# A five-layer tower in float32: later x blocks and parameters on the GpSimd queue, and a joint centring of the last two pieces

## Chip, cores and metric

The kernel runs on all 8 cores of one Trainium2 chip. Each core does 256 of the 2048 rows and keeps to itself. The time is the device time of the slowest core, in microseconds; the time before is the median of 3 runs.

## What is computed

```python
linear_out = x @ linear_w + linear_b                 # x is 2048 x 1024, all weights 1024 x 1024
deep_out = silu(x @ deep1_w + deep1_b)
deep_out = silu(deep_out @ deep2_w + deep2_b)
cross_term = x * (x @ cross_w.T) + cross_b
cross_out = cross_term @ proj_w + proj_b
combined = concatenate([linear_out, deep_out, cross_out], axis=-1)
combined = (combined - bn_mean) * rsqrt(bn_var + BN_EPS) * bn_gamma + bn_beta
out = silu(combined @ out_w + out_b)                 # out_w is 3072 x 1024
mu = mean(out, axis=-1, keepdims=True)
var = mean(square(out - mu), axis=-1, keepdims=True)
out = (out - mu) * rsqrt(var + LN_EPS) * ln_gamma + ln_beta
```

## The kernel before

Every float32 operand is split in two: a high part that is rounded (a copy on ScalarE) and a low part, the rest (a subtraction on VectorE). A product is three terms, high times high, high times low and low times high. The five layers hold features on the partitions and rows as columns; the last product (`z`) has rows on the partitions, in two row tiles.

The weights come as a stream of chunks of 128x1024 (512 KB) that SyncE loads into a ring of six (`w_raw`). ScalarE writes the high part of a chunk and VectorE the low part (`w_hi` and `w_ready` count the splits), and TensorE uses them in order. `bank` is PSUM, eight banks of 512 columns.

**The head.** The first layer (deep1) has no time to wait for whole chunks. Its eight chunks come in 17 pieces, listed in `LEAD`: chunk 0 in three (256, 256 and 512 columns), each later chunk in two halves of 512 (256 KB each). A piece of chunk 2, say, holds weights for x block 2 (first half) or 3 (second half). A split of piece i is the i-th count of `w_ready`, and `split_count(c)` is the number of splits when chunk c is whole: 3, 5, 7, 9 and 11 for chunks 0 to 4. Even chunks hold features 0 to 511 of two x blocks, odd ones features 512 to 1023 of the same two. So the first half of chunk 4 is the first piece to need x block 4, and the first half of chunk 6 the first to need block 6. For chunks 0 to 5 TensorE does the high steps of a piece (L299) and then its low steps (L304); for chunks 6 and 7 it goes feature by feature, low step first, and waits for `w_ready` of the whole piece.

x comes as eight blocks of 128x256 (128 KB each). SyncE loads blocks 0 and 1 between its first pieces. GpSimd issues the rest, two by two: 2 and 3 once the first x block is split, 4 and 5 once chunk 0 is, 6 and 7 once chunk 1 is (L691). Right behind them, with no wait, it issues the parameters (`prm`, 68 KB: biases and batch norm, L692). It then waits for them and works out the batch-norm scale and shift in nine small operations (L700 to L709). After chunk 7 is used it loads three broadcast rows for the epilogue (L713 to L715). ScalarE and VectorE split each x block just ahead of the first piece that needs it (L426, L529). ScalarE's first reading of `prm` is the silu of tile 0 (L486).

**The middle.** From L368 and L372 on, TensorE works on tiles of eight steps each; ScalarE copies the low half of a bank (L459), VectorE adds the other (L560), and both split the next chunks between. Tile t + 8 uses the bank of tile t again.

**The tail.** The last 6 steps of the second row tile are ordered by piece, so that its three pieces (512, 256 and 256 columns, in banks 2, 4 and 5) end one after the other. ScalarE applies the silu in PSUM (L521), VectorE collects statistics (L632, L637), centres each piece and multiplies by `ln_gamma` (L642), and finishes it with `rstd` from GpSimd and `ln_beta` (L651). SyncE stores each finished piece. `y_centred` counts the centring operations, one for row tile 0 and three for row tile 1.

Of the kernel before, what the change touches and what calls it, by code (L numbers as in the profile page):

```python
# [17 lines left out]
ROWS, D = 2048, 1024  # L18
# [31 lines left out]
Z_PIECES = ((0, 0, 512, 0), (0, 512, 1024, 1), (1, 0, 512, 2), (1, 512, 768, 4), (1, 768, 1024, 5))  # L50
# [30 lines left out]
def split_count(c):  # L81

    return sum(piece[0] <= c for piece in LEAD) + max(c + 1 - K, 0)


def rec_tower(nc, x_t, stream, params, rows, out):
    ctx = ExitStack()
    with ctx:  # L88
        def sb(name, shape, dt=F32):
            return ctx.enter_context(nc.sbuf_tensor(name, shape, dt))  # L90

        def sem(name):
            return ctx.enter_context(nc.semaphore(name))
# [21 lines left out]
        y = sb("y", [P, RT, D])  # L115
        out_bias = sb("out_bias", [P, D])
        ln_gamma = sb("ln_gamma", [P, D])
# [10 lines left out]
        mv = sb("mv", [P, RT, 2])  # L128
        rstd = sb("rstd", [P, RT])
        bank = ctx.enter_context(nc.psum_tensor("bank", [P, 8, N], F32))  # L130
# [12 lines left out]
        w_ready = sem("w_ready")  # L143
# [19 lines left out]
        y_centred = sem("y_centred")  # L163
# [6 lines left out]
        def z_out(piece):  # L170
            r, lo, hi, b = piece
            return bank[:, b, 0:hi - lo]
# [85 lines left out]
        @block.sync  # L258
        def _(sp):
            def load_x(i):  # L260
                lo, hi = X_PIECES[i]
                if lo > 1:
                    return
                sp.dma_start(x_raw[:, lo:hi, :], x_t[lo:hi].rearrange("k p r -> p k r")).then_inc(x_loaded[i], 16)  # L264

            def lead_source(i):

                c, lo, hi = LEAD[i]
                if c % 2:
                    pair = stream[WIDE + lo // (2 * P):WIDE + hi // (2 * P), :, c // 2 * 2 * P:(c // 2 + 1) * 2 * P]  # L270
                    return pair.rearrange("m p n -> p m n")
                return stream[c // 2, :, lo:hi]

            def lead_target(i):

                return lead(w_raw, i).rearrange("p (m n) -> p m n", n=2 * P) if LEAD[i][0] % 2 else lead(w_raw, i)

            for i, (c, _, _) in enumerate(LEAD):
                for piece in x_with(i):
                    load_x(piece)  # L280
                if c >= RAW:
                    sp.wait_ge(w_ready, split_count(c - RAW))
                sp.dma_start(lead_target(i), lead_source(i)).then_inc(lead_loaded[i], 16)  # L283
            for c in range(K, CHUNKS):

                sp.wait_ge(w_ready, split_count(c - RAW))
                sp.dma_start(w_raw[:, c % RAW, :], stream[c]).then_inc(w_loaded[c % RAW], 16)
            for i, (r, lo, hi) in enumerate(STORES):

                sp.wait_ge(y_final, i + 1)  # L290
                sp.dma_start(out[r * P:(r + 1) * P, lo:hi], y[:, r, lo:hi]).then_inc(y_stored, 16)
            sp.wait_ge(y_stored, 16 * len(STORES))
# [3 lines left out]
        def _(pe):  # L296
# [29 lines left out]
            for i, piece in enumerate(LEAD):  # L326
                c, _, upto = piece
                if c >= OUTER:
                    continue
                steps = sorted(lead_steps(piece))  # L330
                pe.wait_ge(w_hi, i + 1)
                pe.wait_ge(x_ready, x_piece_of(steps[-1][0]) + 1)
                for k, m in steps:
                    w, _ = first_tile(k, m)
                    hi_step(m, w, x_split, k)
                pe.wait_ge(w_ready, i + 1)
                for k, m in steps:
                    _, w = first_tile(k, m)
                    last = lo_step(m, w, x_split, k)
                if upto == D:  # L340
                    last.then_inc(chunk_done, 1)
# [183 lines left out]
        def _(dve):  # L525
# [108 lines left out]
            def centre(r):  # L634

                dve.wait_ge(stats_ready, D // Q * (r + 1))
                nc.vector.bn_aggr(mv[:, r, :], stats[:, r, :, :].rearrange("p h s -> p (h s)")).then_inc(mv_ready, 1)  # L637
                dve.wait_ge(mv_ready, r + 1)

                parts = [(z_out(p), p[1], p[2]) for p in Z_PIECES if p[0] == 1] if r else [(y[:, 0, :], 0, D)]  # L640
                for part, lo, hi in parts:
                    nc.vector.scalar_tensor_tensor(out=part, in0=part, scalar=mv[:, r, 0:1], in1=ln_gamma[:, lo:hi],  # L642
                                                   op0=ALU.subtract, op1=ALU.mult).then_inc(y_centred, 1)

            def finish(i):

                r, lo, hi = STORES[i]
                part = z_out(Z_PIECES[i]) if r else y[:, r, lo:hi]
                dve.wait_ge(y_centred, i if r else 1)
                dve.wait_ge(rstd_ready, r + 1)  # L650
                nc.vector.scalar_tensor_tensor(out=y[:, r, lo:hi], in0=part, scalar=rstd[:, r:r + 1],  # L651
                                               in1=ln_beta[:, lo:hi], op0=ALU.mult, op1=ALU.add).then_inc(y_final, 1)
# [4 lines left out]
            for i in (0, 1):  # L657
                add_out_bias(i)
                piece_stats(i)
            centre(0)  # L660
            finish(0)
            add_out_bias(2)
            finish(1)
            piece_stats(2)
            for i in (3, 4):
                piece_stats(i)
            centre(1)
            for i in (2, 3, 4):
                finish(i)


        @block.gpsimd
        def _(pool):
            links = [0]

            def link(ins):

                ins.then_inc(pool_chain, 1)
                links[0] += 1
                pool.wait_ge(pool_chain, links[0])  # L680

            for i, (lo, hi) in enumerate(X_PIECES):
                if lo < 2:
                    continue
                if lo == 2:
                    pool.wait_ge(x_ready, 1)
                elif lo % 2 == 0:
                    pool.wait_ge(w_ready, split_count(lo // 2 - 2))  # L690
                pool.dma_start(x_raw[:, lo:hi, :], x_t[lo:hi].rearrange("k p r -> p k r")).then_inc(x_loaded[i], 16)  # L691
            pool.dma_start(prm[:, :], params).then_inc(prm_loaded, 16)  # L692
            link(nc.gpsimd.memset(exps[:, :], -0.5))
            link(nc.gpsimd.memset(bn_eps[:, :], BN_EPS))
            link(nc.gpsimd.memset(ln_eps[:, :], LN_EPS))


            pool.wait_ge(prm_loaded, 16)
            tt = nc.gpsimd.tensor_tensor
            link(tt(scale[:, :], prm[:, VAR:VAR + 3 * K], bn_eps[:, :], ALU.add))  # L700
            link(tt(scale[:, :], scale[:, :], exps[:, :], ALU.pow))
            link(tt(scale[:, :], scale[:, :], prm[:, GAMMA:GAMMA + 3 * K], ALU.mult))
            link(tt(shift[:, 0:K], prm[:, LIN_B:LIN_B + K], prm[:, MEAN:MEAN + K], ALU.subtract))
            link(tt(shift[:, K:2 * K], bn_eps[:, K:2 * K], bn_eps[:, K:2 * K], ALU.subtract))
            link(tt(shift[:, K:2 * K], shift[:, K:2 * K], prm[:, MEAN + K:MEAN + 2 * K], ALU.subtract))
            link(tt(shift[:, 2 * K:3 * K], prm[:, PROJ_B:PROJ_B + K], prm[:, MEAN + 2 * K:MEAN + 3 * K],
                    ALU.subtract))
            link(tt(shift[:, :], shift[:, :], scale[:, :], ALU.mult))
            tt(shift[:, :], shift[:, :], prm[:, BETA:BETA + 3 * K], ALU.add).then_inc(bn_ready, 1)  # L709


            pool.wait_ge(chunk_done, K)
            pool.dma_start(out_bias[:, :], rows[2:3, :].to_broadcast([P, D])).then_inc(ln_loaded, 16)  # L713
            pool.dma_start(ln_gamma[:, :], rows[0:1, :].to_broadcast([P, D])).then_inc(ln_loaded, 16)
            pool.dma_start(ln_beta[:, :], rows[1:2, :].to_broadcast([P, D])).then_inc(ln_loaded, 16)  # L715
            pool.wait_ge(ln_loaded, 48)

            for r in range(RT):

                pool.wait_ge(mv_ready, r + 1)  # L720
                link(tt(rstd[:, r:r + 1], mv[:, r, 1:2], ln_eps[:, :], ALU.add))  # L721
                tt(rstd[:, r:r + 1], rstd[:, r:r + 1], exps[:, 0:1], ALU.pow).then_inc(rstd_ready, 1)
# [43 lines left out]
```

## Time and profile before

| what | value |
|---|---|
| median of 3 runs | 194.84 us (194.71 to 194.9) |
| the profiled execution's own time | 195.3 us |
| span of its slowest core (7) | 193.3 us |
| spans of the other cores | 191.6 to 193.2 us |
| TensorE busy | 184.0 us, 95% of the span |
| VectorE busy | 129.6 us, 67% |
| ScalarE busy | 110.8 us, 57% |
| GpSimd busy | 16.4 us, 8% |
| chain that ended last, by engine | PE 85%, DMA 7%, SyncE's queue 4%, DVE 2%, issue 1%, ACT 1% |

The profile shows one execution. "Busy" of TensorE has modelled ends. The chain is followed back from the last instruction to whatever released each step. In a timeline a bracket at a row's end gives the idle time ahead of the row, and what ended it; "x4" joins four instructions of the same form that follow one another. A span is the time from a core's first to its last instruction; the execution's own time has some 2.0 us more around it.

### The profile page before, as it was taken

Reading aid. Unit: us, or ns where it says so; the run is one execution under the profiler, and the core shown is the slowest. Engines: PE = TensorE matmul, PEld = TensorE weight load, DVE = VectorE, ACT = ScalarE, POOL = GpSimd, SP = SyncE. Lnnn points to the kernel's source line nnn. Section 1 sums busy time; section 2 is a strip of 40 time slices with the busy share of each in tenths; the row PEclk is TensorE's granted clock in tenths of the full one; section 3 lists DMA queues with packets and bytes.
Section 4 is the critical chain, followed back from the end, with each engine's and each line's share of the span. In section 5 each row is a group of like instructions: output and inputs, shape, how many; then the busy total and the mean of one; then the engine's idle time right before and its main releaser. Section 6 shows DMA issues by size and latency. Waiting matters only on the chain.

```text
span 193.3 us, 2704 instructions; the slowest of 8 cores (191.6 to 193.3 us)
## 1 busy us (share of the span) xinstructions
PE 184.0 (95%) x974; PEld 159.0 (82%) x974; DVE 129.6 (67%) x203; ACT 110.8 (57%) x192; POOL 16.4 (8%) x30
## 2 busy tenths in 40 slices
PE   7799899999999999999999999999999999999960
PEld 7688788888888888888888888888888888888850
DVE  1265589769999787789876777844543455363684
ACT  3365589789997866789567656843344333421120
POOL 0260591210000000000000000000000000000310
PEclk9999999999999999999999999999999999999997
DMA  3999999999977967556887676689765670000023
GB/s 33 301 268 299 322 295 277 314 220 218 336 275 237 241 191 213 147 186 204 213 278 204 191 205 175 182 213 298 216 181 187 199 210 3 0 0 0 3 109 109
DMA packets 13309, 37.47 MB, mean 194 GB/s; under 512 B 1440, under 2 KB 4256, under 8 KB 13296
## 3 DMA queue, kind: packets, MB, share of 16 engines
q1 hardware_dynamic: 12544, 34.87, 61.3%
q0 software_dynamic: 752, 2.43, 5.3%
q8 instruction: 8, 0.13, 0.3%
q14 instruction: 5, 0.04, 0.1%
HBM read 36.25 MB, written 1.05 MB: 193 GB/s over the span
## 4 chain that ended last, share of the span: by engine, by line
PE 85%; DMA 7%; SPq 4%; DVE 2%; issue 1%; ACT 1%; DVEq 0%
PE bank L368 30%; PE bank L372 16%; PE bank L385 11%; PE bank L390 11%; PE bank L387 11%; DMA w_raw<-stream 7%; SPq L283 3%; PE bank L299 3%; PE bank L304 1%; DVE y L651 1%; DVE bank L642 1%; SPq L264 0%; ACT w_split L430 0%; DVE stats L632 0%; DVEq L88 0%
## 5 line engine op out<-in xcount | busy, mean ns | idle before, releaser
L542 DVE TENSOR_TENSOR w_split<-w_raw,w_split 128x1024 fp32r<-128x1024 f32 x56 | 68.5, 1224 | 35.3 <-ACT w_split L438 35.2
L438 ACT ACTIVATE w_split<-w_raw 128x1024 fp32r<-128x1024 f32 x56 | 58.8, 1052 | 28.7 <-PE bank L390 28.0
L368 PE MATMUL bank<-x_split,w_split 128*128 128x512 f32 x128 | 32.0, 392 | 0.0
L368 PEld LDWEIGHTS bank<-x_split,w_split 128*128 128x128 f32 x128 | 23.1, 189 | 4.1
L299 PE MATMUL bank<-x_split,w_split 128*128 128x512 f32 x64 | 19.3, 400 | 1.6 <-ACT w_split L430 1.6
L372 PEld LDWEIGHTS bank<-x_split,w_split 128*128 128x128 f32 x128 | 17.5, 190 | 1.2
L372 PE MATMUL bank<-x_split,w_split 128*128 128x256 f32 x128 | 17.8, 282 | 0.0
L534 DVE TENSOR_TENSOR w_split<-w_raw,w_split 128x512 fp32r<-128x512 f32 (+1 forms) x17 | 11.1, 662 | 7.5 <-ACT w_split L430 7.4
L368 PE MATMUL bank<-h_split,w_split 128*128 128x512 f32 x64 | 16.0, 392 | 0.0
L368 PE MATMUL bank<-cross_split,w_split 128*128 128x512 f32 x64 | 16.0, 392 | 0.0
L464 ACT ACTIVATE lows<-bank,shift,scale 128x256 f32<-128x256 f32 x16 | 9.0, 561 | 10.9 <-PE bank L372 10.9
L430 ACT ACTIVATE w_split<-w_raw 128x512 fp32r<-128x512 f32 (+1 forms) x17 | 10.0, 602 | 7.4 <-DMA w_raw<-stream 7.2
L299 PEld LDWEIGHTS bank<-x_split,w_split 128*128 128x128 f32 x64 | 11.1, 188 | 3.8 <-ACT w_split L430 2.1
L721 POOL TENSOR_TENSOR rstd<-mv,ln_eps 128x1 f32<-128x1 f32 x2 | 1.4, 702 | 146.7 <-DVE mv L637 146.7
L387 PE MATMUL bank<-w_split,h_split 128*128 128x512 f32 (+1 forms) x38 | 13.5, 356 | 0.0
L385 PE MATMUL bank<-w_split,h_split 128*128 128x512 f32 (+1 forms) x38 | 13.5, 356 | 0.0
L368 PEld LDWEIGHTS bank<-h_split,w_split 128*128 128x128 f32 x64 | 11.5, 189 | 2.1
L368 PEld LDWEIGHTS bank<-cross_split,w_split 128*128 128x128 f32 x64 | 11.5, 189 | 2.1
L390 PE MATMUL bank<-w_split,h_split 128*128 128x512 f32 (+1 forms) x38 | 12.9, 355 | 0.0
L387 PE MATMUL bank<-w_split,deep_norm 128*128 128x512 f32 x32 | 12.5, 389 | 0.0
L385 PE MATMUL bank<-w_split,deep_norm 128*128 128x512 f32 x32 | 12.5, 389 | 0.0
L385 PE MATMUL bank<-w_split,proj_norm 128*128 128x512 f32 x32 | 12.4, 389 | 0.0
(75 smaller groups left out, 276.2 us busy)
## 6 DMA issues: line engine op xcount, KB each, us to landing
w_raw<-stream SPq DMA_DIRECT2D x56, 512.0 KB, 4.9
w_raw<-stream SPq DMA_DIRECT2D x15, 256.0 KB, 11.1
x_raw<-x_t POOLq DMA_DIRECT2D x6, 128.0 KB, 7.6
out<-y SPq DMA_DIRECT2D x3, 256.0 KB, 2.3
out_bias<-rows POOLq DMA_DIRECT2D x1, 512.0 KB, 8.4
ln_gamma<-rows POOLq DMA_DIRECT2D x1, 512.0 KB, 10.7
ln_beta<-rows POOLq DMA_DIRECT2D x1, 512.0 KB, 15.0
x_raw<-x_t SPq DMA_DIRECT2D x2, 128.0 KB, 4.5
```

Of the source, the lines that this page charges most:

```text
L283: sp.dma_start(lead_target(i), lead_source(i)).then_inc(lead_loaded[i], 16)
L299: return nc.tensor.matmul(bank[:, b, :], w, act[:, k, :, :].rearrange("p h r -> p (h r)"), start=k == 0, stop=k == K - 1)
L368: nc.tensor.matmul(bank[:, t % BANKS, :], hi[:, k, :], source[layer][:, k, :, :].rearrange("p h r -> p (h r)"), start=k == 0, stop=False)
L372: last = nc.tensor.matmul(bank[:, t % BANKS, 0:R], lo[:, k, :], source[layer][:, k, 0, :], start=False, stop=k == K - 1)
L385: nc.tensor.matmul(z_out(p), hi, w_hi_part[:, p[1]:p[2]], start=q == first, stop=False, skip_group_check=joins)
L387: nc.tensor.matmul(z_out(p), hi, w_lo_part[:, p[1]:p[2]], start=False, stop=False, skip_group_check=joins)
L390: last = nc.tensor.matmul(z_out(p), lo, w_hi_part[:, p[1]:p[2]], start=False, stop=q in stops or p is WHOLE and q == tail - 1, skip_group_ ...
L430: nc.scalar.activation(lead(w_split[:, :, 0, :], i), lead(w_raw, i), ACT.Copy).then_inc(w_hi, 1)
L438: nc.scalar.activation(w_split[:, c % SPLIT, 0, :], w_raw[:, c % RAW, :], ACT.Copy).then_inc(w_hi, 1)
L464: done = nc.scalar.activation(low, part, ACT.Identity, bias=shift[:, at:at + 1], scale=scale[:, at:at + 1])
L534: nc.vector.tensor_tensor(lead(w_split[:, :, 1, :], i), lead(w_raw, i), lead(w_split[:, :, 0, :], i).bitcast(F32), ALU.subtract).then_inc( ...
L542: nc.vector.tensor_tensor(w_split[:, c % SPLIT, 1, :], w_raw[:, c % RAW, :], w_split[:, c % SPLIT, 0, :].bitcast(F32), ALU.subtract).then_ ...
```

## The change

GpSimd waits longer before two of its issues. x blocks 6 and 7 go once chunk 2 is split (the seventh split; before: chunk 1, the fifth), and the parameters, which had no wait of their own, once chunk 4 is (the eleventh). Blocks 4 and 5 keep their wait. In the tail the two pieces of 256 columns of the second row tile are centred in one operation over banks 4 and 5, so that `y_centred` ends at 3 in place of 4.

```diff
-                parts = [(z_out(p), p[1], p[2]) for p in Z_PIECES if p[0] == 1] if r else [(y[:, 0, :], 0, D)]
-                for part, lo, hi in parts:
-                    nc.vector.scalar_tensor_tensor(out=part, in0=part, scalar=mv[:, r, 0:1], in1=ln_gamma[:, lo:hi],
+                if r:
+                    (_, lo, hi, _), (_, mid, end, _) = Z_PIECES[2:4]
+                    parts = [(z_out(Z_PIECES[2]), ln_gamma[:, lo:hi]),
+                             (bank[:, Z_PIECES[3][3]:Z_PIECES[3][3] + 2, 0:end - mid],
+                              ln_gamma[:, mid:D].rearrange("p (b n) -> p b n", b=2))]
+                else:
+                    parts = [(y[:, 0, :], ln_gamma[:, :])]
+                for part, gamma in parts:
+                    nc.vector.scalar_tensor_tensor(out=part, in0=part, scalar=mv[:, r, 0:1], in1=gamma,
                                                    op0=ALU.subtract, op1=ALU.mult).then_inc(y_centred, 1)
...
-                dve.wait_ge(y_centred, i if r else 1)
+                dve.wait_ge(y_centred, min(i, 3) if r else 1)
...
+            chunk_split = {4: 0, 6: 2}
             for i, (lo, hi) in enumerate(X_PIECES):
                 if lo < 2:
                     continue
                 if lo == 2:
                     pool.wait_ge(x_ready, 1)
-                elif lo % 2 == 0:
-                    pool.wait_ge(w_ready, split_count(lo // 2 - 2))
+                elif lo in chunk_split:
+                    pool.wait_ge(w_ready, split_count(chunk_split[lo]))
                 pool.dma_start(x_raw[:, lo:hi, :], x_t[lo:hi].rearrange("k p r -> p k r")).then_inc(x_loaded[i], 16)
+            pool.wait_ge(w_ready, split_count(4))
             pool.dma_start(prm[:, :], params).then_inc(prm_loaded, 16)
```

GpSimd's queue in the head. The three pairs of x blocks and the parameters, before; a wait in brackets stands ahead of the row that has it:

```order
L691 DMA x_raw<-x_t 128x256 [waits x_ready]
L691 DMA x_raw<-x_t 128x256
L691 DMA x_raw<-x_t 128x256 [waits w_ready]
L691 DMA x_raw<-x_t 128x256
L691 DMA x_raw<-x_t 128x256 [waits w_ready]
L691 DMA x_raw<-x_t 128x256
L692 DMA prm<-params 128x136
L693 MEMSET exps 128x24
```

and of the change:

```order
L699 DMA x_raw<-x_t 128x256 [waits w_ready]
L699 DMA x_raw<-x_t 128x256
L699 DMA x_raw<-x_t 128x256 [waits w_ready]
L699 DMA x_raw<-x_t 128x256
L701 DMA prm<-params 128x136 [waits w_ready]
L702 MEMSET exps 128x24
```

The order is the same; the third pair waits for a later count, and the parameters have a wait of their own.

VectorE at the end of the program, from the second row tile's statistics on:

```order
 L632 BN_STATS stats<-bank 128x6 x4
 L637 BN_AGGR mv<-stats 128x2
-L642 SCALAR_TENSOR_TENSOR bank<-bank,mv,ln_gamma 128x512
-L642 SCALAR_TENSOR_TENSOR bank<-bank,mv,ln_gamma 128x256 x2
-L651 SCALAR_TENSOR_TENSOR y<-bank,rstd,ln_beta 128x512
-L651 SCALAR_TENSOR_TENSOR y<-bank,rstd,ln_beta 128x256 x2
+L649 SCALAR_TENSOR_TENSOR bank<-bank,mv,ln_gamma 128x512
+L649 SCALAR_TENSOR_TENSOR bank<-bank,mv,ln_gamma 128x2x256
+L658 SCALAR_TENSOR_TENSOR y<-bank,rstd,ln_beta 128x512
+L658 SCALAR_TENSOR_TENSOR y<-bank,rstd,ln_beta 128x256 x2
```

Two operations of 256 columns have become one of 2x256; line numbers apart, all else stands where it stood.

## Rows read from the trace of the kernel before

**Rows 1.** Cores: span and mean granted TensorE clock, cores 3 and 7.
```profile
core 3: 193.2 us, clock 0.992
...
core 7: 193.3 us, clock 0.993
```

**Rows 2.** Timeline, core 7, TensorE: start us, us, what, idle before.
```profile
21.73 0.63 PE L304 MATMUL bank<-x_split,w_split 128*128 128x256 f32 x4
22.95 1.19 PE L299 MATMUL bank<-x_split,w_split 128*128 128x512 f32 x4 [0.59 <-ACT w_split L430]
...
25.39 0.75 PE L304 MATMUL bank<-x_split,w_split 128*128 128x256 f32 x5
...
31.51 1.98 PE L368 MATMUL bank<-x_split,w_split 128*128 128x512 f32 x8
```

**Rows 3.** Timeline, core 7, ScalarE, 22 to 30 us.
```profile
22.27 1.32 ACT L430 ACTIVATE w_split<-w_raw 128x512 fp32r<-128x512 f32 x2 [1.97 <-DMA w_raw<-stream]
23.49 0.40 ACT L426 ACTIVATE x_split<-x_raw 128x256 fp32r<-128x256 f32 x1
...
29.64 0.51 ACT L486 ACTIVATE vals<-totals,prm 128x256 f32<-128x256 f32 x1 [0.38 <-DVE totals L560]
```

**Rows 4.** DMA queues, core 7, GpSimd's: packets, MB, share; 16 to 18, 18 to 20 us.
```profile
q0 software_dynamic: 125, 0.35, 52.6%
...
q0 software_dynamic: 60, 0.14, 34.3%
```

**Rows 5.** Timeline, core 7, GpSimd, 12 to 30 us.
```profile
12.04 1.06 POOL L691 DMA_DIRECT2D x_raw<-x_t  x2 [0.55 <-DVE w_split L534]
...
21.33 0.23 POOL L700 TENSOR_TENSOR scale<-prm,bn_eps 128x24 f32<-128x24 f32 x1 [7.24 <-DMA prm<-params]
...
29.44 0.24 POOL L709 TENSOR_TENSOR shift<-shift,prm 128x24 f32<-128x24 f32 x1
```

**Rows 6.** DMA issues, core 7, KB, us to landing: block 6 (12.04), parameters (13.10).
```profile
x_raw<-x_t POOLq DMA_DIRECT2D x1, 128.0 KB, 7.4
...
prm<-params POOLq DMA_DIRECT2D x1, 68.0 KB, 8.1
```

**Rows 7.** Timeline, core 7, VectorE, 10 to 31 us.
```profile
10.31 1.44 DVE L534 TENSOR_TENSOR w_split<-w_raw,w_split 128x512 fp32r<-128x512 f32 x2 [0.18 <-ACT w_split L430]
...
14.38 0.69 DVE L534 TENSOR_TENSOR w_split<-w_raw,w_split 128x512 fp32r<-128x512 f32 x1
...
20.33 0.69 DVE L534 TENSOR_TENSOR w_split<-w_raw,w_split 128x512 fp32r<-128x512 f32 x1 [0.30 <-ACT w_split L430]
...
24.56 0.69 DVE L534 TENSOR_TENSOR w_split<-w_raw,w_split 128x512 fp32r<-128x512 f32 x1
...
30.68 0.41 DVE L560 TENSOR_TENSOR totals<-bank,lows 128x256 f32<-128x256 f32 x1
```

**Rows 8.** Timelines, core 3: TensorE ahead of chunk 6, VectorE's splits 7 to 9.
```profile
24.99 0.91 PE L304 MATMUL bank<-x_split,w_split 128*128 128x256 f32 x5
...
15.09 1.89 DVE L534 TENSOR_TENSOR w_split<-w_raw,w_split 128x512 fp32r<-128x512 f32 x3
```

**Rows 9.** DMA issues: block 4 on core 3 (10.41), block 7 on core 2.
```profile
x_raw<-x_t POOLq DMA_DIRECT2D x1, 128.0 KB, 7.2
...
x_raw<-x_t POOLq DMA_DIRECT2D x1, 128.0 KB, 9.4
```

**Rows 10.** One line, core 7: VectorE's first reading of scale and shift, L586.
```profile
L586 DVE TENSOR_SCALAR vals<-silu_out,scale,shift x8: 406/408/411, 62.3 to 83.2; 128x256 f32<-128x256 f32 x8
```

**Rows 11.** The chain that ended last, core 7: tile 9.
```profile
34.44 1.84 PE bank L368 x8
```

**Rows 12.** Timeline, core 7, VectorE, centring and finishing the second row tile.
```profile
187.79 0.76 DVE L642 SCALAR_TENSOR_TENSOR bank<-bank,mv,ln_gamma 128x512 f32<-128x512 f32 x1
...
188.85 0.48 DVE L642 SCALAR_TENSOR_TENSOR bank<-bank,mv,ln_gamma 128x256 f32<-128x256 f32 x1
189.24 0.74 DVE L651 SCALAR_TENSOR_TENSOR y<-bank,rstd,ln_beta 128x512 f32<-128x512 f32 x1
```

## The prediction, made before the changed kernel ran

> **What bounds the kernel now.** First the span and the cores. The profiled execution spans 193.3 us on core 7, with core 3 at 193.2 [rows 1]. Then the chain that ended last: nearly all of it is TensorE, which runs back to back from the first layer's end to the epilogue. Two stretches are left in which something else sets the pace: the first 31 us, where the DMA queues feed the first layer, and the last 7 us, where VectorE normalises the second row tile. The change touches one thing in each.
>
> In the head I read TensorE's timeline on core 7. The second half of chunk 4 ends its four low steps at 21.73 + 0.47 = 22.20, yet the first half of chunk 5 begins at 22.95: a hole of 0.75 us (0.59 is listed as idle; the rest is the modelled end of the matmul before) [rows 2]. ScalarE's row says why: its split of that piece began at 22.27 after 1.97 us of waiting for a DMA of w_raw [rows 3]. From 22.95 on TensorE has no hole up to tile 8 at 31.51 [rows 2]. So on core 7 the landing of the first half of chunk 5 fixes the start of everything that follows.
>
> What was in the way of that landing: between 16 and 20 us the GpSimd queue used 52.6% and 34.3% of the sixteen DMA engines, 2 x 0.526 + 2 x 0.343 = 1.74 us of them all, to move 0.49 MB [rows 4]. That is x blocks 4 to 7 (0.52 MB) and the parameters (0.07 MB), less a little moved before. Blocks 6 and 7 and the parameters are 0.33 of these 0.59 MB. An estimate of their share, by bytes, is 0.33 / 0.49 x 1.74 = 1.17 us.
>
> **The change, part by part.**
> 1. Blocks 6 and 7. Before, they were issued at 12.04, on the fifth split [rows 5]. Now they wait for the seventh, the second half of chunk 2, which ends on core 7 at 14.38 + 0.69 = 15.07 [rows 7]; with the 0.3 us seen between the fifth split's end, 10.31 + 1.44 = 11.75, and the old issue [rows 5, 7] they go at 15.4, 3.3 us later. Nothing but the parameters is queued behind them on GpSimd; no other queue changes. Before, block 6 took 7.4 us to land [rows 6]; on core 3 block 4, which had no neighbour close ahead of it in the queue, took 7.2 [rows 9]. That is the nearest row for the new place, where block 6 follows block 4 by some 5 us in place of 1.6. I take 7.4: block 6 lands at 22.8 on core 7.
> When is it needed? Block 6's high split began at 23.49 and the low split of the first half of chunk 6 ended at 24.56 + 0.69 = 25.25: 1.76 us from the one to the other [rows 3, 7]. TensorE began that piece at 25.39 + 0.47 = 25.86 [rows 2], and with the hole gone it would at 25.11. So block 6 may land up to 25.11 - 1.76 = 23.35. It is in time by half a microsecond. Block 7 is wanted 1.4 us of matmuls later and is issued 0.5 later: covered.
> 2. The parameters. They now wait for the eleventh split, which ends at 20.33 + 0.69 = 21.02 [rows 7]; issued at 21.3, with the 8.1 us of before [rows 6] they land at 29.4, and ScalarE's first silu, which reads them, began at 29.64 [rows 3]. Behind this wait on ScalarE stand tile 1's low half and the splits. The cover: tile 1's total was ready at 30.68 + 0.41 = 31.09 [rows 7], and TensorE needs that bank only for tile 9, at 34.44 [rows 11]. That leaves 3.3 us, so it costs nothing even if the landing takes 9.4 us. On GpSimd the nine operations from 21.33 to 29.68 [rows 5] move to some 29.5 to 37.9; their product is first read at 62.3 [rows 10]. The broadcasts behind them go perhaps 1 us later, and are read in the epilogue only.
> 3. What leaves the queue. Of the 1.17 us some 0.8 or more should go behind the first half of chunk 5 (the parameters and most of both blocks), which covers the 0.75 us hole. Core 7: -0.75. On core 3 there is hardly a hole to fill: the row of five low steps that ends in front of chunk 6's piece took 0.91 us where core 7's took 0.75 [rows 2, 8], a stall of 0.16. Core 3: -0.16. Since core 3 spans only 0.1 us less than core 7 [rows 1], it would end last. Its span would go from 193.2 to 193.04, so the slowest core gains 0.26. Which core ends last differs between executions: the plain mean of both cores' gains is 0.45. The bounds are nothing and 0.75; I take 0.33.
> 4. The tail. Three centring operations become two. Those of 256 columns follow each other by 189.24 - 188.85 = 0.39 us; the first, of 512, by 188.85 - 0.39 - 187.79 = 0.67 [rows 12]. Two of 256 in one should take the 0.67 of a 512: saved 2 x 0.39 - 0.67 = 0.11 us, all on the path, since VectorE is never idle there and the stores only follow. An operation over two banks has no row. Its ends are no gain (as long as both were) and 0.12 (the fixed part alone: duration 0.76 less 0.48 for 256 columns makes 0.28 per 256, against a step of 0.39, a little over 0.1). I take 0.11. The new wait value (3 for the last two pieces) is met when the joint operation ends; no engine waits longer.
>
> Sum: -0.33 - 0.11 = -0.44 us. Against this execution's 195.3 (span 193.3 and 2.0 around it) that is 194.86; against the median of the runs shown, 194.84, it is **194.4 us**. About 0.2%, or 0.39 us, is what a measurement can tell from no change; the forecast is just beyond it.
>
> **A rule against the trace.** The trace shows 7.2 to 9.4 us from issue to landing for 128 KB [rows 6, 9]. The Trainium skill, in DMA: Bandwidth & Descriptors, section Queues, rings and completion order, says that each DMA engine takes turns between the queues that have work, one packet at a time. By that rule a block would be served at once beside the weights and wait for nobody's backlog; the rows do not agree. By the Trainium skill's rule the time would be rival A's below, 194.65, by the rows it is the forecast's.
>
> **The rivals.**
> A. *The blocks stay ahead.* If blocks 6 and 7 are served soon after their issue, they still pass before the first half of chunk 5, and only the parameters get out of its way: 0.07 of 0.49 MB, or 0.25 us on core 7. Core 3 keeps at best its 0.16. Slowest core: 193.3 - 0.25 = 193.05 and 193.04; with the tail -0.36 at best, and -0.1 to -0.2 if the DMA engines merely shuffle their order: 194.65. For it: the total of bytes before 31 us hardly changes, and core 3 has no hole. Against: 7.4 us of latency puts the blocks at 22.8. The Trainium skill's rule above, if it held, would bring this about. Chance 0.33.
> B. *Block 6 becomes the bound (slower).* On core 3 the seventh split ends at 15.09 + 0.69 = 15.78 [rows 8], so block 6 goes at 16.08. TensorE there begins chunk 6's piece at 24.99 + 0.47 = 25.46 if nothing holds it [rows 8], so with the lag of 1.76 block 6 must land by 23.70, 7.6 us after issue. Beyond that each microsecond of latency is one of span. With core 2's 9.4 us [rows 9] it is +1.8, and 196.4 in all; with 8.5 it is 0.88, so 193.2 + 0.88 - 0.11 = 193.97, or +0.67: 195.5. It decides for slower from a latency of 8.2 on. For it: the landings seen run from 7.2 to 9.4, on both sides of 7.6. Against: the longest latencies were blocks behind neighbours. Chance 0.18.
> C. *The parameters come over 3.3 us late*, that is with over 11 us of latency, and hold TensorE at tile 9. Each microsecond more is one of span; at 12 us +0.5. Chance 0.03.
> D. *The head does nothing*, and the tail alone stays: -0.1, 194.7. I count it with A.
>
> **How the numbers follow.** Forecast 0.46, A with D 0.33, B 0.18, C 0.03. Some of A lies beyond 0.39 us and some of the forecast's case within; these cancel, about: faster 0.45, same 0.36, slower 0.19. The range starts at the full hole with the tail, 0.75 + 0.12, and 0.1 for a median that moves by itself: 193.85. At the top it takes in B at a latency of 8.4: 195.4.
>
> **What would show it.** In the changed profile: (1) GpSimd's issues of blocks 6 and 7 at about 15.4 and 15.9 and of the parameters at about 21.3; (2) ScalarE's split of the first half of chunk 5 before 21.6 and no hole on TensorE near 22.5; (3) block 6's split not waiting for its DMA beyond 23.4, which on core 3 is the tightest; (4) the first silu at about 29.5 with at most a short wait for the parameters and no hole on TensorE at 34; (5) two centring operations in the tail, 0.67 us apart, and 1.34 us from the first to the finishing one in place of 1.45. Wrong would be: the w_raw landing unmoved (A), ScalarE waiting for x_raw with a hole on TensorE behind it (B), or a two-bank operation of over 0.9 us.

## The result, and the profile after

The changed kernel takes 194.34 us (median of 11 runs, 193.85 to 194.68); the kernel before, in runs beside it, 194.9 (11 runs). The ratio is 0.9967 with a 95% interval of 0.9954 to 0.9979: -0.64 us, between -0.90 and -0.41. That is faster by more than the 0.39 us that a measurement can tell. Runs in which the cores of a die were held at a lower clock are left out of every ratio and mean here, though not of the medians.

Span and mean granted clock of the changed kernel's cores, to compare with [rows 1]:

```profile
core 0: 192.7 us, clock 0.989
core 1: 192.7 us, clock 0.994
...
core 3: 192.1 us, clock 0.990
...
core 7: 191.6 us, clock 0.993
```

GpSimd's timeline on core 0, the slowest, answers to [rows 5]:

```profile
15.35 1.06 POOL L699 DMA_DIRECT2D x_raw<-x_t  x2 [5.85 <-DVE w_split L534]
21.19 0.53 POOL L701 DMA_DIRECT2D prm<-params  x1 [4.77 <-DVE w_split L534]
...
27.29 1.25 POOL L709 TENSOR_TENSOR scale<-prm,bn_eps 128x24 f32<-128x24 f32 x1 [5.11 <-DMA prm<-params]
```

The issues stand at 15.35 and 21.19. The forecast, 15.4 and 21.3, was for core 7, where they stand at 14.71 and 19.82; over the eight cores they are at 14.5 to 15.9 and 19.2 to 21.2. The brackets of the first two give what GpSimd now waits for: a VectorE split. What it does afterwards is later by 6 us, and nobody waits for it: its product is first read at 62.3 us [rows 10].

ScalarE's timeline on core 3, around the piece that set the pace before, answers to [rows 3]:

```profile
18.99 1.83 ACT L430 ACTIVATE w_split<-w_raw 128x512 fp32r<-128x512 f32 x3
21.58 0.42 ACT L426 ACTIVATE x_split<-x_raw 128x256 fp32r<-128x256 f32 x1 [0.75 <-DMA x_raw<-x_t]
```

Before, on the same core, the first half of chunk 5 stood like this:

```profile
21.69 0.63 ACT L430 ACTIVATE w_split<-w_raw 128x512 fp32r<-128x512 f32 x1 [2.00 <-DMA w_raw<-stream]
```

Three pieces run together from 18.99: the second half of chunk 4 and both of chunk 5. There is no wait for w_raw ahead of the first half of chunk 5, where core 3 stood idle for 2.00 us before and core 7 for 1.97. The wait that is left is for x block 6. It is much the same on all eight cores: the longest wait for w_raw between 19.3 and 22.7 us had a mean of 1.82 us per core before (1.21 to 2.31), and has 0.13 (at most 0.54). Part of the wait has only moved: on cores 0 and 3 ScalarE now waits 1.89 and 1.38 us for the first half of chunk 4, just ahead of that stretch. On core 0 this is behind the 0.32 us of idle time at 19.29 in the next rows.

TensorE's timeline on core 0, with [rows 2, 8] to compare:

```profile
19.29 1.20 PE L299 MATMUL bank<-x_split,w_split 128*128 128x512 f32 x4 [0.32 <-ACT w_split L430]
...
24.53 1.00 PE L304 MATMUL bank<-x_split,w_split 128*128 128x256 f32 x5
...
30.81 2.01 PE L368 MATMUL bank<-x_split,w_split 128*128 128x512 f32 x8
```

The row of five at 24.53 takes 1.00 us where 0.75 is its unheld length [rows 2]: 0.25 us of stall ahead of chunk 6, behind block 6, which ScalarE split only at 23.42 on this core. So the new bound of rival B is there, on one core of eight, at a quarter of a microsecond. The same row was longer than 0.75 us before as well, on three cores: 1.02 on cores 1 and 2 and 0.91 on core 3. Those three stalls are gone. Added over the eight cores, TensorE's listed holes from 17.9 us up to tile 8 came to 2.19 us before and come to 0.32 now: 0.23 us per core. Ahead of 17.9 us they have grown, though. From the first real matmul to tile 8 the listed holes of all cores sum to 3.21 us before and to 5.33 now, and that stretch takes 23.52 us in the mean before and 23.74 now. Tile 8 starts earlier (30.27 us in the mean for 30.64), but only because the first matmul does. This one trace shows the wait gone; it does not show the head shorter.

The tail on core 0 answers to [rows 12]:

```profile
187.13 1.42 DVE L649 SCALAR_TENSOR_TENSOR bank<-bank,mv,ln_gamma 128x512 f32<-128x512 f32 x2
...
187.79 0.75 DVE L649 SCALAR_TENSOR_TENSOR bank<-bank,mv,ln_gamma 128x512 f32<-128x512 f32 x1
...
188.45 1.52 DVE L658 SCALAR_TENSOR_TENSOR y<-bank,rstd,ln_beta 128x512 f32<-128x512 f32 x3
```

The timeline merges the two centring operations in its first row; a narrower window gives the second, which starts at 187.79. It is the one over two banks: 0.75 us long, and 0.66 to the next operation, as for one bank. From the first centring to the first finishing operation it is 188.45 - 187.13 = 1.32 us, in place of 1.45, on all eight cores.

### The profile page after: what moved, and what is told of

It reads as the page before. It is cut to its first block, busy times and chain, and to the rows that moved or that the text cites. A ratio compares the mean times of both kernels' runs of the same rounds, so it can differ in the third digit from the quotient of the medians.

```text
span 192.7 us, 2703 instructions; the slowest of 8 cores (191.5 to 192.7 us)
## 1 busy us (share of the span) xinstructions
PE 183.9 (95%) x974; PEld 158.9 (82%) x974; DVE 129.3 (67%) x202; ACT 110.3 (57%) x192; POOL 16.8 (9%) x30
## 4 chain that ended last, share of the span: by engine, by line
PE 89%; DMA 6%; DVE 1%; ACT 1%; issue 1%; DVEq 0%
PE bank L368 31%; PE bank L372 16%; PE bank L385 11%; PE bank L390 11%; PE bank L387 11%; PE bank L299 6%; DMA x_raw<-x_t 6%; PE bank L304 3%; DVE bank L649 0%; DVEq L88 0%; ACT x_split L426 0%; DVE y L658 0%; ACT w_split L430 0%; DVE stats L632 0%; DVE x_split L529 0%
## 5 line engine op out<-in xcount | busy, mean ns | idle before, releaser
L299 PE MATMUL bank<-x_split,w_split 128*128 128x512 f32 x64 | 19.2, 399 | 1.1 <-ACT w_split L430 1.0
L534 DVE TENSOR_TENSOR w_split<-w_raw,w_split 128x512 fp32r<-128x512 f32 (+1 forms) x17 | 10.6, 658 | 3.7 <-ACT w_split L430 3.4
L385 PE MATMUL bank<-w_split,proj_norm 128*128 128x512 f32 x32 | 12.4, 389 | 0.0
L387 PE MATMUL bank<-w_split,proj_norm 128*128 128x512 f32 x32 | 12.4, 389 | 0.0
```

The costliest lines, as they stand in the source:

```text
L299: return nc.tensor.matmul(bank[:, b, :], w, act[:, k, :, :].rearrange("p h r -> p (h r)"), start=k == 0, stop=k == K - 1)
L385: nc.tensor.matmul(z_out(p), hi, w_hi_part[:, p[1]:p[2]], start=q == first, stop=False, skip_group_check=joins)
L387: nc.tensor.matmul(z_out(p), hi, w_lo_part[:, p[1]:p[2]], start=False, stop=False, skip_group_check=joins)
L534: nc.vector.tensor_tensor(lead(w_split[:, :, 1, :], i), lead(w_raw, i), lead(w_split[:, :, 0, :], i).bitcast(F32), ALU.subtract).then_inc( ...
```

## The experiments

**Three theories stood against each other.** The order theory: what counts is what the DMA engines move ahead of the first half of chunk 5. The parameter theory: the parameters' small packets alone were in the way. The tail theory: the head is hidden, and the joint centring is all. Each kernel below is the kernel before with a part of the change, unless it says otherwise. In the first four only the traces serve.

**e1, the wait of blocks 6 and 7.** The parameters have no wait of their own here and are queued behind the blocks, so they too go later, at 15.3 to 16.7 us instead of 11.9 to 13.3. No kernel moves the blocks and leaves the parameters early.

```diff
                 elif lo % 2 == 0:
-                    pool.wait_ge(w_ready, split_count(lo // 2 - 2))
+                    pool.wait_ge(w_ready, split_count({4: 0, 6: 2}[lo]))
```

> Only x blocks 6 and 7 move (from the fifth to the seventh split); parameters go right behind them, the tail is that of before. Order theory (what matters is what lands ahead of the first half of chunk 5): the blocks and the parameters all leave its way, about 1.1 us of DMA time, -0.3 to -0.5 us. Parameter theory (only the parameters' 68 KB in small packets matter): they go 3.3 us later here too, -0.1 to -0.2. Tail theory (the head is hidden behind its start, all the gain is the joint centring): 0.

202.75 us, and the kernel before beside it 202.63: a ratio of 1.003 with an interval of 0.996 to 1.010, from three executions against two. The kernels of e1 to e4, and the kernel before beside them, ran on a chip that granted TensorE 0.93 to 0.96 of its clock instead of 0.99:

```profile
core 0: 197.8 us, clock 0.950
...
core 7: 200.2 us, clock 0.936
```

No time measured there can tell half a microsecond. The trace says more: the longest wait for w_raw near 20 us has a mean of 0.26 us per core.

**e2, the parameters alone.**

```diff
+            pool.wait_ge(w_ready, split_count(4))
             pool.dma_start(prm[:, :], params).then_inc(prm_loaded, 16)
```

> Only the parameters wait for the eleventh split. Order theory: a fifth of the bytes leaves the way, -0.1 to -0.25 us. Parameter theory: nearly the whole gain of the head, -0.3 to -0.5. Tail theory: 0.

202.12 us, no interval. Its wait for w_raw is still there, a mean of 1.60 us per core.

**e3, the joint centring alone** (the diff of the change without its two new waits).

> Only the joint centring of the last two pieces. All theories but one: the operations from the first centring to the first finishing one take 1.32 us in place of 1.45, -0.13 us in the time. Tail theory: -0.5 or more.

202.31 us, no interval. The wait for w_raw has a mean of 2.16 us. From centring to finishing it takes 1.32 us on every core.

**e4, both waits, tail of before** (the diffs of e1 and e2).

> Both waits in the head, the tail of before. Order theory: -0.4 to -0.5 us, and e4 and e3 sum to the change's -0.64. Tail theory: 0.

203.07 us, ratio 1.012 (0.993 to 1.030): nothing can be told. The wait has a mean of 0.17 us.

The traces already say that the wait goes when the blocks move, with the parameters behind them, and stays when the parameters alone move. The next three are one execution each, on a chip at 0.99; the kernel before took 195.12 beside them.

**e5, blocks 6 and 7 one chunk later still** (on the changed kernel).

```diff
-            chunk_split = {4: 0, 6: 2}
+            chunk_split = {4: 0, 6: 3}
```

> The changed kernel, with x blocks 6 and 7 one chunk later still (the ninth split, about 17.9 us). Block 6 then lands at 25 to 26 us where the kernel can bear about 23.4. If its landing is what bounds (rival B's mechanism, 1 us of span for each us of latency past the limit), TensorE has a hole of 1.5 to 2.5 us ahead of chunk 6 and its tile 8 starts as much later. If latency is short when the queue ahead is empty (turns between queues), it lands by 22 and nothing happens.

Spans of 191.7 to 192.6 us, 194.68 us in all. The ninth split comes soon after the seventh, so the issue moved by a microsecond only, to 15.8 to 16.8. Block 6 took 6.2 to 6.8 us to land and came at 22.2 to 23.4. GpSimd, ScalarE and TensorE on core 4, the worst:

```profile
16.75 1.06 POOL L699 DMA_DIRECT2D x_raw<-x_t  x2 [5.96 <-DVE w_split L534]
...
23.49 0.42 ACT L426 ACTIVATE x_split<-x_raw 128x256 fp32r<-128x256 f32 x1 [2.61 <-DMA x_raw<-x_t]
...
25.21 0.38 PE L304 MATMUL bank<-x_split,w_split 128*128 128x256 f32 x1 [0.74 <-DVE w_split L534]
```

The chain can be read off: landing, ScalarE at 23.49, TensorE 1.72 us later, after 0.74 us of idling. Four cores of eight have such a hole (0.16 to 0.74 us), 1.73 us in all where the change has 0.32. Rival B's mechanism is there in this trace. The holes are smaller than the 1.5 to 2.5 us expected, as block 6 landed 2 to 3 us earlier than the 25 to 26 us that was put down: it was issued earlier than 17.9, and it took 6.2 to 6.8 us.

**e6, the parameters after the seventeenth split** (on the changed kernel).

```diff
-            pool.wait_ge(w_ready, split_count(4))
+            pool.wait_ge(w_ready, split_count(7))
```

> The changed kernel, with the parameters only after the seventeenth split (about 27.5 us). With 6 to 8 us of latency they land at 33.5 to 35.5; the first silu waits 4 to 6 us. By my cover of 3.3 us TensorE then has a hole of 1 to 3 us near tile 9; if the cover is larger (the ring of banks), no hole.

196.47 us, spans 193.0 to 194.5. GpSimd issued them at 25.1 to 26.5 and they landed at 31.1 to 32.6. Core 0, ScalarE's first silu and its split of chunk 13, and TensorE's tiles 9 and 13:

```profile
32.48 0.51 ACT L486 ACTIVATE vals<-totals,prm 128x256 f32<-128x256 f32 x1 [3.80 <-DMA prm<-params]
...
45.25 1.04 ACT L438 ACTIVATE w_split<-w_raw 128x1024 fp32r<-128x1024 f32 x1
```

```profile
33.86 2.09 PE L368 MATMUL bank<-x_split,w_split 128*128 128x512 f32 x8 [1.52 <-DVE totals L560]
46.34 2.14 PE L368 MATMUL bank<-x_split,w_split 128*128 128x512 f32 x8 [1.07 <-ACT w_split L438]
```

Tile 9 began 33.86 - 32.48 = 1.38 us after the late silu. On the kernel before, tile 9 began at 34.44 [rows 11], so the silu could have been as late as 33.06 there: 3.4 us of cover, where I had worked out 3.3. The cover differs from core to core: the silu's wait less the hole behind it is 3.80 - 1.52 = 2.28 us on core 0, and 3.3 to 3.9 on the seven others. Past it the hole comes as forecast, on all eight cores (0.21 to 1.52 us). What I had not seen is the second one: ScalarE has not caught up by 46 us. On core 0 the silu and the split of chunk 13 both stand 3.7 us later than in the change (28.81 and 41.60 there), and TensorE waits for that split for 1.07 us, and for 1.07 to 1.11 on all eight cores. Past its cover, a late parameter costs twice.

**e7, block 2 issued at once** (on the changed kernel).

```diff
-                if lo == 2:
+                if lo == 3:
                     pool.wait_ge(x_ready, 1)
```

> The changed kernel, with x block 2 issued at once instead of after the first x split. After the change what is left in the head are holes of 0.3 to 0.9 us at 13 to 14 us, where ScalarE waits for block 2. If they are worth anything they go; if the 128 KB delay the first weights instead, TensorE starts up to 0.4 us later and nothing is won.

194.95 us, spans 191.0 to 193.0. TensorE has no listed hole between 12 and 31 us on any core. But the hole at 9 to 10 us, in front of chunk 1, is there on five cores, up to 1.67 us, and the first real matmul begins at 6.88 in the mean, against 6.53 in the change. Tile 8 starts at 30.30 us in the mean, against 30.27. By this one execution nothing is won.

**e8 to e10, the parts again, timed** on a chip at 0.99; e8 is e1's kernel, e9 is e2's, e10 is e3's.

> Only x blocks 6 and 7 move, timed again (the chip of e1 to e4 had granted TensorE 0.93 of its clock and took 202 us). e1's trace shows that this alone takes away ScalarE's 2 us wait for the first half of chunk 5. Order theory: -0.3 to -0.5 us. Tail theory: 0.

> Only the parameters wait, timed again. e2's trace still has ScalarE's 2 us wait for the first half of chunk 5. Order theory: 0 to -0.2 us. Parameter theory: -0.3 to -0.5.

> Only the joint centring, timed again: -0.13 us by its 1.32 in place of 1.45 us. Tail theory: -0.5 or more.

| kernel | ratio (95% interval) | mean wait for w_raw, us | TensorE holes, sum of 8 cores, us | centring to end, mean, us |
|---|---|---|---|---|
| before | 1 | 1.82 | 2.19 | 5.73 |
| e8, blocks 6 and 7 (parameters behind them) | 0.9992 (0.9973 to 1.0011) | 0.04 | 0.43 | 5.84 |
| e9, parameters | 0.9991 (0.9975 to 1.0006) | 1.34 | 1.47 | 5.77 |
| e10, centring | 1.0016 (0.9995 to 1.0036) | 1.54 | 1.75 | 5.51 |
| the change | 0.9967 (0.9954 to 0.9979) | 0.13 | 0.32 | 5.53 |

The wait and the holes are those defined above; the last column is the span's end less the start of the first centring of the second row tile. Each part by itself stays within what the slowest core's time can tell. ScalarE's timelines on core 3 of e8 and e9 show what each does:

```profile
18.07 1.37 ACT L430 ACTIVATE w_split<-w_raw 128x512 fp32r<-128x512 f32 x2 [0.26 <-DMA w_raw<-stream]
20.36 0.42 ACT L426 ACTIVATE x_split<-x_raw 128x256 fp32r<-128x256 f32 x1 [0.91 <-DMA x_raw<-x_t]
20.68 0.62 ACT L430 ACTIVATE w_split<-w_raw 128x512 fp32r<-128x512 f32 x1
```

```profile
17.85 0.62 ACT L430 ACTIVATE w_split<-w_raw 128x512 fp32r<-128x512 f32 x1
20.55 1.23 ACT L430 ACTIVATE w_split<-w_raw 128x512 fp32r<-128x512 f32 x2 [2.08 <-DMA w_raw<-stream]
21.68 0.40 ACT L426 ACTIVATE x_split<-x_raw 128x256 fp32r<-128x256 f32 x1
```

With the blocks moved, the wait is for the block (0.91); with the parameters moved, it is still for the weights (2.08). A steadier measure than the slowest core is the mean of a run's eight spans: 192.21 us for before (32 runs, standard error 0.04), 192.05 for e8 and 192.03 for e9 (0.04 each), 192.22 for e10 (0.05). By it e8 is worth -0.15 us and the parameters -0.18, each with a standard error of 0.06, and the centring, against its trace, nothing. In the traces on chips at 0.99 the kernels with three centring operations take 5.73, 5.84, 5.77 and 5.72 us from centring to the end (before, e8, e9, e12), those with two 5.53, 5.51, 5.68, 5.58, 5.58 and 5.67 (the change, e10, e5, e6, e7, e11), each a mean of eight cores. That is 5.76 against 5.59 us: -0.17, of which 0.13 are VectorE's and the rest lies in when the stores land, which differs by up to 0.5 us between cores of one execution.

**e11, e5's kernel timed.**

> The changed kernel with x blocks 6 and 7 after the ninth split, timed. e5's trace has holes of 0.16 to 0.74 us ahead of chunk 6 on four cores, so rival B says +0.2 to +0.5 against the change, -0.1 to -0.4 against before; if those holes only take the place of others, it equals the change, -0.6.

194.75 us, ratio 1.0003 (0.9985 to 1.0021). That is between -0.29 and +0.41 us; by the mean of eight spans it is 192.11 (standard error 0.08), or -0.10. The change's interval, -0.90 to -0.41, lies wholly below, though it was measured beside other runs of the kernel before. So one microsecond more of delay gives up at least a part of the gain, as rival B would have it. That block 6 is the reason is not shown: e5's trace of the same kernel has five holes behind the blocks, but this one has only one (0.29 us on core 0), and its tile 8 starts earlier than the change's, at 29.84 us in the mean.

**e12, e4's kernel timed**: both waits, tail of before.

> Both waits in the head with the tail of before, timed again. The order theory, with what the traces show so far: the change takes 0.23 us of listed TensorE holes per core out of the head and 0.19 us out of the tail, so this one should be at -0.25 us, and its trace should have no wait of ScalarE of over 1 us for the first half of chunk 5. If the two waits help more together than one by one (their times were each within what can be told), -0.4 or more. Tail theory: 0.

194.68 us against 195.16, ratio 0.9978 (0.9958 to 0.9998): -0.43 us, between -0.82 and -0.04. By the mean of eight spans it is 192.06 against 192.46, -0.41 (standard errors 0.03 and 0.04). e8's and e9's add up to -0.33, though the parameters' move is in both of them. ScalarE on core 3 again has its three pieces in a row:

```profile
19.20 1.66 ACT L430 ACTIVATE w_split<-w_raw 128x512 fp32r<-128x512 f32 x3
21.71 0.42 ACT L426 ACTIVATE x_split<-x_raw 128x256 fp32r<-128x256 f32 x1 [0.85 <-DMA x_raw<-x_t]
```

The tail theory falls with this kernel, which has the old tail and is faster. The parameter theory falls as an account of the wait, which stays in e2 and e9; as an account of the time it is not excluded, since e9's interval reaches from -0.49 to +0.12 us and its mean of spans is as low as e8's. No kernel tried gains more over the kernel before than the changed one.

## Why the prediction came out as it did

*Total.* Forecast -0.44 us and 194.4; measured -0.64 (-0.90 to -0.41) and 194.34. The order theory is what the forecast rested on. Head and tail: -0.43 by e12 and -0.17 by the traces' tails make -0.60, near the whole. But e12's interval reaches from -0.82 to -0.04 and e10's times show nothing of the tail, so the split into these two is not shown; that the two waits gain is.

*Blocks 6 and 7.* Forecast: issued at 15.4, landed by 7.4 us, and out of the way of the first half of chunk 5. Issued at 14.5 to 15.9, and the wait for the weights gone on all cores (0.13 for 1.82 us; in e8 0.04). What leaves the queue was put at 1.17 us of all DMA engines, 0.8 or more of them behind that piece. GpSimd's queue on core 7 of the change, 16 to 18 and 18 to 20 us, answers to [rows 4]:

```profile
q0 software_dynamic: 38, 0.09, 15.4%
...
q0 software_dynamic: 39, 0.12, 18.8%
```

That is 2 x 0.154 + 2 x 0.188 = 0.68 us where it was 1.74, so 1.06 us have left these four. The latency was over-sized: block 6 took 6.2 to 8.0 us, 6.8 in the mean, against 8.0 before on the same eight cores. I had taken the old place's number, core 7's 7.4, where it is 6.6 now; the price of rival B stood on it.

*The parameters.* Landing was put at 29.4 with 8.1 us. It was 25.6 to 27.4, with 6.0 to 6.9 us. The silu did not wait for them on any core. With e6's lag the 3.3 us of cover come out at 3.4 for core 7, and in e6 itself at 2.3 to 3.9. Rival C's slope was under-sized: past the cover there is a second hole at 46 us.

*What the head is worth.* I read 0.75 us of hole on core 7 and 0.16 on core 3 and took 0.33. The 0.33 itself was a choice between 0.26 and 0.45 that no row decides. By the traces the listed holes that went after 17.9 us are 0.23 us per core; by the times the head gave 0.43, which the forecast is near partly by luck. The reasoning that core 3 would end last and hold the gain to 0.26 did not carry over: in the execution profiled after, core 3 had a span of 192.1 and cores 0 and 1 were last. The first real matmul began at 5.58 to 7.05 us in that execution and at 6.12 to 7.85 in the one before, for the same work in front of it. The start of tile 8 does not tell the kernels apart either. Its mean is 30.64 us before, 30.27 in the change, 30.10, 30.09 and 29.94 in e8, e9 and e12, and 30.07 in e10, whose head is that of before. Such differences between executions are as large as the whole effect, so a sum made on one execution's last core has a wide error that my range covered and my argument did not name.

*The tail.* Forecast 1.34 us from centring to finishing, seen 1.32; forecast -0.11, -0.13 on VectorE. The two-bank operation has the same 0.66 us step as the 512 columns of one bank.

*Rival A* (the blocks stay ahead) is excluded: block 6 landed 6.2 to 8.0 us after its issue, and the first half of chunk 5 was there before it on every core. The prediction's step from long landings to queues that do not take turns does not hold, as the last section's rows show. *Rival B* was seen in its beginning (0.25 us on core 0), and more of it in e5's trace with one more chunk of delay. *Rival C's* 11 us of latency never came; the parameters took 6.9 us at most in the change.

*Left open.* Why the parameters alone are worth as much as e8's move (-0.18 and -0.15 by the mean spans), though the wait for the weights stays at 1.34 us. And why e10's times do not show the 0.17 us of its trace: its interval, -0.05% to +0.36%, just excludes it. Kernels that differ in a few instructions may differ by a tenth of a microsecond for other reasons; that was not tried. So it is shown that the two waits gain, and that they take ScalarE's wait away; that they gain because of that wait is argued.

## What to carry to other kernels

Read what moved on the DMA engines just ahead of the transfer that something waits for, and ask of each item when its reader needs it: here, asking later for 0.33 MB was worth 0.4 us. Then put the late ones as late as their readers bear and no later; with one chunk more a part of the gain was gone. Take the price from timed runs of the parts: the start of a core's work differed between executions by as much as the change was worth. And when a transfer is moved, do not carry its old latency along: block 6 took 8.0 us at the old place and 6.8 at the new one, with the same bytes.

## What the runs showed that was not expected

The latency of the same 128 KB block from GpSimd falls as it is issued later: 8.0 us in the mean when issued 1.3 to 2.7 us after the pair ahead of it (before), 6.8 when 4.5 to 6.9 us after it (the change), 6.5 one microsecond later still (e5). The 68 KB of parameters went from 8.7 to 6.4 us. Two issue records on core 4, block 6 of e5 and the parameters of the change:

```profile
x_raw<-x_t POOLq DMA_DIRECT2D x1, 128.0 KB, 6.7
```

```profile
prm<-params POOLq DMA_DIRECT2D x1, 68.0 KB, 6.5
```

Half the bytes take as long, so most of it is not their own transfer. The shortest landing of a block or of the parameters from this queue, over all the traces, was 5.4 us (the parameters of e9, core 5).

Where the time goes can be read from the queues. On core 0 of the change, blocks 6 and 7 were issued at 15.35 and 15.88 and landed at about 23.4 and 24.0. GpSimd's queue from 16 to 19 us, then both queues from 19 to 22:

```profile
q0 software_dynamic: 7, 0.01, 1.1%
```

```profile
q1 hardware_dynamic: 455, 0.72, 80.9%
q0 software_dynamic: 86, 0.25, 27.1%
```

For more than three microseconds after the issue the queue moves next to nothing; then the 0.25 MB of both blocks pass within three, beside 0.72 MB of weights. Most of the latency lies ahead of the block's packets. The prediction took the long landings as evidence against the turns between queues that the Trainium skill describes (DMA: Bandwidth & Descriptors, section Queues, rings and completion order). That does not follow, since these rows show both queues served side by side once both have packets. What holds the first packets back was not tried.
